# Two convolution layers on eight cores: chunk slots dealt anew, chunk 3 converted earlier

**Trace summary.** The page is one execution under the profiler, slowest core; times in us unless marked ns, Lnnn a source line. Parts: engine busy times, 40 slices in busy tenths (PEclk is TensorE's granted clock), DMA queues, the critical chain, the costliest instruction groups (busy, mean ns, idle before and its releaser), DMA issues.

```text
span 419.2 us, 10248 instructions; the slowest of 8 cores (412.4 to 419.2 us)
## 1 busy us (share of the span) xinstructions
PE 370.5 (88%) x4223; PEld 296.1 (71%) x4223; DVE 260.5 (62%) x591; ACT 224.2 (53%) x344; POOL 148.5 (35%) x102
## 2 busy tenths in 40 slices
PE   0988899988999996999999999899999999857980
PEld 0844688866778685877788787777778788746870
DVE  6756899774258484978148586968135243686640
ACT  5424878477927306465927506565927444497000
POOL 1033249034845306325763407225855241200000
PEclk9999999996999999899999999999999999998996
DMA  7999000124597873794698863783692949778997
GB/s 246 284 338 318 9 1 2 56 57 114 144 241 201 236 216 85 243 258 119 214 257 227 268 196 102 230 249 113 236 217 68 282 113 278 186 208 197 279 341 287
DMA packets 35024, 80.87 MB, mean 193 GB/s; under 512 B 4929, under 2 KB 21314, under 8 KB 31394
## 3 DMA queue, kind: packets, MB, share of 16 engines
q1 hardware_dynamic: 34978, 80.22, 65.8%
HBM read 21.94 MB, written 18.87 MB: 97 GB/s over the span
## 4 chain that ended last, share of the span: by engine, by line
PE 34%; DVE 12%; SPq 7%; POOL 6%; ACT 6%; DMA 6%; issue 4%; ACTq 0%; DVEq 0%
PE pcd L1378 12%; PE pab L1260 6%; PE pab L1261 5%; PE pab L1262 5%; SPq L342 4%; POOL xs L482 3%; DMA vv<-hl 3%; SPq L319 3%; POOL hl L465 3%; DVE mx L856 3%; ACT big L522 3%; DVE big L1047 3%; DVE big L1059 3%; ACT hl L535 2%; DVE bst L845 1%
## 5 line engine op out<-in xcount | busy, mean ns | idle before, releaser
L482 POOL TENSOR_TENSOR xs<-big,xs 128x480 fp32r<-128x480 f32 (+1 forms) x60 | 70.2, 1195 | 58.2 <-ACT xs L553 58.2
L1378 PE MATMUL pcd<-vv,k_h 64*64 64x288 f16 x1792 | 88.2, 288 | 2.3 <-issue 1.1
L465 POOL TENSOR_TENSOR hl<-big,hl 128x1152 f16<-128x1152 f32 x24 | 55.3, 2312 | 95.3 <-ACT hl L535 94.3
L1059 DVE SCALAR_TENSOR_TENSOR big<-pcd,kout,big 128x576 f32<-128x576 f32 x64 | 51.9, 811 | 39.0 <-PE pcd L1378 38.8
L1260 PE MATMUL pab<-fh,dynh 128*128 128x480 f32 (+1 forms) x180 | 72.5, 403 | 2.0 <-DVE fl L1030 1.7
L1378 PE MATMUL pcd<-vv,k_l 64*64 64x288 f16 x896 | 69.2, 288 | 2.7 <-issue 2.7
L1262 PE MATMUL pab<-fh,dynl 128*128 128x480 f32 (+1 forms) x180 | 69.8, 388 | 0.0
L1261 PE MATMUL pab<-fl,dynh 128*128 128x480 f32 (+1 forms) x180 | 69.7, 387 | 0.0
L522 ACT ACTIVATE big<-big,b_t,s_t 128x1152 f32<-128x1152 f32 x32 | 42.8, 1336 | 40.9 <-DMA big<-big 32.4
L1378 PEld LDWEIGHTS pcd<-vv,k_h 64*64 64x64 f16 x1792 | 52.2, 106 | 13.5 <-issue 9.0
L1047 DVE SCALAR_TENSOR_TENSOR big<-pcd,cols,big 128x480 f32<-128x480 f32 (+1 forms) x80 | 51.3, 695 | 10.8 <-PE pcd L1262 10.8
(11 more groups left out here) (158 smaller groups left out, 522.0 us busy)
## 6 DMA issues: line engine op xcount, KB each, us to landing
big<-big SPq DMA_DIRECT2D x128, 144.0 KB, 3.4
out<-big SPq DMA_DIRECT2D x15, 1152.0 KB, 6.8
vv<-hl SPq DMA_DIRECT2D x104, 156.5 KB, 4.6
big<-x SPq DMA_DIRECT2D x12, 1152.0 KB, 9.2
big<-x SPq DMA_DIRECT2D x8, 576.0 KB, 10.3
big<-kw SPq DMA_DIRECT2D x1, 2048.0 KB, 31.0
fh_half<-fl_half SPq DMA_DIRECT2D x8, 156.5 KB, 3.1
xs_half<-hl SPq DMA_DIRECT2D x8, 156.5 KB, 3.9
```

The lines of the kernel that those rows point to most:

```text
L465: pool.tensor_tensor(hl_data(n, c, g, 1), x_planes(n, c, g).rearrange("p (q a w) -> p q a w", q=2, w=HW), hl_data(n, c, g, 0), ALU.subtrac ...
L482: pool.tensor_tensor(xs_natural(1, n, i), by_plane(x_tile(n, c, t)), f32(xs_natural(0, n, i)), ALU.subtract).then_inc(xs_lo, 1)
L1059: vec.scalar_tensor_tensor(out=dst, in0=acc, scalar=kout[:, 2:3], in1=dst, op0=ALU.mult, op1=ALU.add).then_inc(out_done, 1)
L1378: ins = pe.matmul(acc, w_[64 * h:64 * h + 64, p, tap, :], v[64 * h:64 * h + 64, j, low, rows, kc:kc + HW], start=tap == 0 and term == 0, s ...
```

**Old kernel.**

- time, median of 3 runs: 420.85 us (420.39 to 421.01)
- profiled execution, its own time: 420.96 us
- its span on the slowest core: 419.2 us (cores: 412.4 to 419.2)
- PE busy: 370.5 us, 88%
- DVE / ACT / POOL busy: 260.5 / 224.2 / 148.5 us
- DMA moved: 80.87 MB, mean 193 GB/s
- granted TensorE clock, core 4: 0.975

**Task.**

```python
# x: (32, 512, 48, 48); _gn: group norm over 32 groups of 16 channels
def layer0(x):                       # input already _gn(x)
    f = relu(einsum('oc,nchw->nohw', Wc, x) + bc)          # 512 -> 128 channels
    # dynW: a 3x3 depthwise-mixed kernel per image from mean(x) and 3x3 block maxima of x
    y = conv3x3(f, dynW)  + b_ad                           # 128 -> 128, per image
    return einsum('oc,nchw->nohw', Wf, y) + bf             # 128 -> 512
x = x + layer0(_gn(x))               # called x1 below
x = x + conv3x3(_gn(x), kernels, feature_group_count=32)   # 32 groups of 16 channels
```

**Patch.** Slots of `big` come from two tables. The result of chunk 3 takes the slot of its own image's x chunk 1 (before: that of result 0 of the same image, freed by a store). For images 2 and 3, x chunk 1 takes the slot in which result 0 of the image before the one under way lay, so its load waits for that store. SyncE issues copy_t of chunk 3 earlier and load_x of chunk 1 later. ScalarE converts chunk 3's halves ahead of f_high(n, 4) and y_high(n, 2), and two of the four squares go behind them. DVE measures the next image's chunk 2 before its chunk 1.

```diff
+X_HOME = [[0, 1, 2, 3], [4, 5, 6, 7], [0, 8, 2, 3], [4, 9, 6, 7]]
+T_HOME = [[8, 9, 10, 1], [9, 10, 1, 5], [10, 1, 5, 8], [0, 10, 2, 3]]
...
-            return big[:, 4 * (n % 2) + c, :]
+            return big[:, X_HOME[n][c], :]
...
-            return big[:, c if n == N - 1 else 8 + (Q * n + c) % T_SLOTS, :]
+            return big[:, T_HOME[n][c], :]
...
-                    if n >= 2:
+                    if n >= 2 and c == 1:
+                        sp.wait_ge(stored[0], (n - 1) * 16)
+                    elif n >= 2:
                         sp.wait_ge(hl_lo, 2 * ((n - 2) * Q + c + 1))
...
+                elif m == 0 and n == N - 1 and c == 1:
+                    sp.wait_ge(stored[0], n * 16)
                 elif m == 0 and n == N - 1:
                     sp.wait_ge(hl_lo, 2 * ((n - 1) * Q + c + 1))
+                elif m == 0 and c == Q - 1:
+                    sp.wait_ge(hl_lo, 2 * (n * Q + 1 + 1))
                 elif m == 0:
-                    before = Q * n + c - T_SLOTS
-                    sp.wait_ge(stored[before % Q], (before // Q + 1) * 16)
+                    sp.wait_ge(stored[c + 1], n * 16)
...
                 copy_v(n - 1, 1, 1)
-                if more:
-                    load_x(n + 1, 1)
+                copy_t(n - 1, 3, 0)
+                copy_t(n - 1, 3, 1)
+                if more:
                     load_x(n + 1, 2)
                 copy_v(n - 1, 2, 0)
                 store(n - 1, 0)
                 copy_v(n - 1, 2, 1)
-                copy_t(n - 1, 3, 0)
-                copy_t(n - 1, 3, 1)
-                if more:
+                if more:
+                    load_x(n + 1, 1)
                     load_x(n + 1, 3)
...
                 converted(n - 1, 2, 1)
-                for c in range(Q):
-                    square(n, c, 0)
+                square(n, 0, 0)
+                square(n, 1, 0)
+                converted(n - 1, 3, 0)
                 f_high(n, 4)
+                converted(n - 1, 3, 1)
                 y_high(n, 2)
-                converted(n - 1, 3, 0)
-                converted(n - 1, 3, 1)
+                square(n, 2, 0)
+                square(n, 3, 0)
...
                 if more:
-                    moments(n + 1, 1)
+                    moments(n + 1, 2)
+                    maxima(n + 1, 2, (0,))
                 f_low(n, 4)
                 y_low(n, 2)
                 output(n - 1, 4)
+                if more:
+                    maxima(n + 1, 2, (1,))
                 output(n - 1, 5)
                 if more:
-                    maxima(n + 1, 1)
+                    maxima(n + 1, 2, (2,))
                 residual(n, 2)
                 if more:
-                    moments(n + 1, 2, FIRST_HALF)
+                    moments(n + 1, 1, FIRST_HALF)
                 output(n - 1, 6)
                 if more:
-                    moments(n + 1, 2, SECOND_HALF)
+                    moments(n + 1, 1, SECOND_HALF)
                 output(n - 1, 7)
                 if more:
-                    maxima(n + 1, 2, (0, 1))
+                    maxima(n + 1, 1, (0, 1))
                 y_low(n, 3)
                 if more:
                     output(n - 1, 8)
-                    maxima(n + 1, 2, (2,))
+                    maxima(n + 1, 1, (2,))
```

More of the change, by code:

```diff
@@ L388, in step @@
                 else:
-                    for c in range(Q - 1):
-                        copy_t(n, c, 0)
+                    copy_t(n, 0, 0)
+                    copy_t(n, 1, 0)
+                    copy_t(n, 2, 0)
                     store(n - 1, 1)
```

**After the run.** Change in run time: +2.3%.

| | before | after |
|---|---|---|
| time | 420.85 us (five runs: 419.19 to 421.01) | two runs: 429.05 and 431.11 us |
| ratio, after to before | 1 | 1.0227 (95%: 1.0183 to 1.0271) |
| profiled execution, its own time | 420.96 us | 429.05 us |
| its span on the slowest core | 419.2 us | 427.3 us |
| PE busy | 370.5 us | 374.5 us |

The changed kernel is slower by 2.3%, 0.0227 x 420.85 = 9.6 us. The median of all its seven runs is 437.85 us, but in five of them, as in every run of the kernel before that was taken beside the first measurement of the last experiment, some cores show a lower granted clock than in the others, so the times in the table and all ratios take only the other runs.

A forecast was written before the change was run, and what follows sets the result against it. TensorE, busy 88% of the span, was taken to bound the kernel; +5.5 less 4.0, +5 less 1.3 to 2, and 0 to -1 in the third step gave about +4 us: 425.0 us, range 419.0 to 430.0.

The forecast's parts named there:

- What bounds the kernel, and what the change removes: TensorE bounds, 88% busy; ScalarE's 14.7 us wait for transposed chunk 3 goes, removing TensorE losses of 4.0 and 1.3 us.
- The new wait: Second high_half of chunk 3 waits for chunk 2's window copies, landing about 152 us; 5 to 6 us in step 1.
- The price of the new wait: c_tile(n, 2) starts near 154 instead of 148.27 us: +5.5 us, and about +5 us one image later.
- What is given back: TensorE's losses at the final 1x1 convolution go: 4.0 us in step 1, 1.3 to 2 us one image later.
- The third step: The step without loads: its copies should land in time, 0 to -1 us.
- The moved loads: Moved x loads cost little, since DVE then runs late anyway.
- The sum: +5.5 less 4.0, +5 less 1.3 to 2, third step 0 to -1: about +4 us.
- The strongest way to the other side: Chunk 2's copies land early enough, no new wait: 414.5 us; chance of faster by over 0.2% was 0.18.

The follow-up runs named there:

- the first measurement of the last experiment: Changed kernel with y_high of tile 2 ahead of the second conversion of chunk 3 on ScalarE; 423.46 us median of four, no ratio could be formed.

**Why the prediction was right in its direction and wrong in its size.**

**The main cause.** The changed kernel loses because ScalarE's queue has the conversion of the second half of chunk 3 ahead of y_high of row tile 2, the high half of the values that the final 1x1 convolution of that tile reads. That conversion waits for window copies of chunk 2 that land near 152 us. So on core 4 y_high ends at 154.2 us instead of 143.7, and TensorE stops 4.65 us in step 1 and 4.1 in step 2 ahead of the convolution of tile 2, which then runs at about half the clock. With these two operations swapped and everything else of the change kept, the ratio to the kernel before went from 1.0227 (1.0183 to 1.0271) to 0.9925 (0.9878 to 0.9972): the place of one operation is worth about 3% of the time, some 12.7 us.

**What bounds the kernel, and what the change removes: right.** The prediction said that TensorE is the limit and that a ScalarE wait of 14.7 us for the transposed chunk 3 stands behind its stop of 3.6 us at tile 3. In the changed trace that wait is 0.64 us and the stop at tile 3 is gone. Chunk 3 was in place at 138.5 us, a little after the 137 that was forecast.

**The new wait: right in its place and its cause.** The prediction said that the second half's conversion would wait for four copies that land near 152 us, and that y_high of tile 2 would stand behind it. The conversion began at 152.50 us, after a wait of 3.38 us. With the 1,152 KB store moved behind those copies the wait was gone on all eight cores, and the ratio fell to 1.0080 (1.0040 to 1.0121). The copies then took 6.0 us from issue to landing on core 4, where they had taken 7.5. The Trainium skill, "DMA: Bandwidth & Descriptors", section "Queues, rings and completion order", says that each DMA engine takes descriptors in the order of the ring. The trace agrees, as these copies landed sooner once the store stood behind them.

**The price of the new wait: the step that failed.** The prediction took the later start of the convolution of tile 2 for the whole price of the wait and put what follows the stop at nothing. Its terms, beside what the traces of the two kernels show (us):

| | forecast | core 4 | the other seven cores |
|---|---|---|---|
| step 1: convolution of tile 2 starts later | 5.5 | 8.1 | 2.9 to 7.0 |
| step 1: it takes longer | 0 | 2.2 | 1.4 to 2.4 |
| step 1: given back before the next step | 4.0 | 5.2 | 1.2 to 3.7 |
| step 2: convolution of tile 2 starts later | 5 | 5.1 | 4.4 to 5.6 |
| step 2: it takes longer | 0 | 2.4 | 1.4 to 2.4 |
| step 2: given back before the next step | 1.3 to 2 | 2.2 | 2.2 to 2.9 |

Starts are counted from the start of the convolution of tile 1, and what is given back from the end of that of tile 2 to the start of that of tile 1 in the next step.

- The clock, put at nothing. After the stop of step 1 TensorE was granted 0.56, near the lower of its two levels, over 155.8 to 161 us, and the convolution took 4.93 us instead of 2.77; in step 2 it took 5.14. This could have been read beforehand: the kernel before shows a granted 0.66 over 166 to 171 us, right after its own stop of 3.6 us, and a convolution of 4.12 us there. With unused matmuls in the stop the granted clock was 1.00, the convolution took 2.9 to 3.1 us on all eight cores, and the time was 428.77 us, ratio 1.0162 (1.0094 to 1.0230); the gain of 2.7 us is in line with that, but it isn't resolved against the 1.0227. The Trainium skill, "TensorE: Matmul & The Clock Gate", section "HAM oscillation — how this bites in real kernels", says that a long enough wait for data between bursts throttles the clock, so that the next burst starts cold. The trace agrees, with 0.56 and 0.55 after stops of 4.65 and 4.1 us.
- The later start in step 1, too small for core 4. There the convolution of tile 2 began at 155.83 us, not near 154. The forecast's own durations give 152 + 1.2 + 0.7 + 0.7 = 154.6; the conversion began 0.5 us later than assumed; and the convolution waits not for y_low alone but also for the DVE output that frees its accumulator, which stands behind y_low in DVE's queue (0.81 us) and was left out. Tile 1 had also begun 0.55 us sooner than before. In step 2, and in step 1 on cores 1, 3, 5 and 6 (4.4 to 5.7 us), the size was right. On core 4 TensorE had lost 3.3 us already ahead of this stop, at a wait of 2.50 us for GpSimd's low halves of x and a low clock after it. Waits of this kind, of 1.0 to 1.6 us, are in the kernel before on three other cores; why they differ from core to core stays open.

**What is given back: about right on the core that was read, and not on the others.** The 4.0 us that the prediction subtracted in step 1 came back on core 4, with 1.2 more. But the stop of 3.6 us that goes away was so long on core 4 alone (2.1 us on core 6, at most 0.5 on the others), and six of the other cores got back only 1.2 to 1.8 us. That the core that was read was also the slowest of the changed kernel is luck.

**The third step: about right.** It was to give 0 to -1 us. On core 4 it gave 0 up to tile 4, whose convolution starts 9.80 us later than before, as that of tile 1 does, and -1.7 us from there to the end of the span.

**The moved loads: they cost little, but not for the reason given.** The prediction said that moved loads of x would cost little, since DVE runs late anyway. DVE was not late but idle: it waits 9.00 us for the next image's chunk 2 ahead of f_low of tile 4. That this costs nothing is luck, as ScalarE was late too: with f_low moved ahead of that wait alone the kernel took 430.25 us, ratio 1.0190 (1.0106 to 1.0273), no gain that can be measured, since f_low then waited for ScalarE. With ScalarE's old order and all else as changed, DVE's late measuring leaves TensorE stops of up to 1.2 us a step on seven cores, and of 2.5 and 3.0 us on core 2, the slowest in that trace. Whether f_low ahead would gain there was not tried.

**The sum.** Forecast was about +4 us. On core 4 it is 8.1 + 2.2 - 5.2 = 5.1 and 5.1 + 2.4 - 2.2 = 5.3, together 10.4; less the 0.55 us ahead of it and the 1.7 at the end that makes the 8.1 us by which the spans differ. By the ratio it is 9.6 us. The clock's 4.5 us are the largest part of what the forecast lacks on this core. The strongest way to the other side was no new wait and 414.5 us; with the two operations swapped the new slots bring a ratio of 0.9925, 417.7 us on 420.85, about half of that gain.

**What to carry to other kernels.**

When work is pulled ahead in an engine's queue because one of its inputs is now early, look at all its inputs: here the transposed chunk was early, but the buffer to write to was not free until copies behind a store had landed, and everything behind in the queue paid for that. Place the operation behind those that the bottleneck needs first: the same slots with the second conversion one place later are faster by 0.75% instead of slower by 2.3%. Price a stop of TensorE of some 4 us with what the trace shows after such stops, here 1.4 to 2.4 us more at half the clock. And before a wait is subtracted, see whether the other cores have it too: the stop of 3.6 us was on one core of eight.

**What the runs showed that was not expected.**

The length of a stop alone does not tell whether the low clock follows. On core 4 of the kernel with the two operations swapped a stop of 2.0 us left the granted clock at 1.00, and on core 0 one of 2.3 us was followed by 0.67 over 148 to 151 us. On core 4 of the changed kernel stops of 2.50, 4.1 and 4.65 us were followed by 0.55 to 0.61. But in the kernel before, stops of 1.6 us on core 0 and 1.5 us on core 7 at the same place were followed by 1.00 on the one and by 0.50 over 140 to 146 us on the other. Eighteen unused matmuls of 128x128 in the stop were enough for 1.00.
